# Fourth key tile of three head groups: sum on VectorE replaced by a matmul with ones, and new orders on every engine

## The diff under test

In groups 2 and 3 of batch 2 and group 0 of batch 3, VectorE adds only key tiles 1 and 2 to tile 0 (SUMMED is 2 there, 3 elsewhere). TensorE multiplies that sum with ones (DN) and then the block of tile 3 (DEN) into the same bank. In the diff's terms `parts` of such a group are tiles 0 and 3. ScalarE may overwrite a block once its sum, or its matmul with ones, is done. The semaphore of finished outputs becomes one for each batch. All five order lists, and the banks in TensorE's, are written anew; the number of all other units is the same.

```diff
+    SUMMED = {(b, g): TT - 1 for b in range(B) for g in range(GROUPS)}
+    SUMMED.update({(2, 2): 2, (2, 3): 2, (3, 0): 2})
...
+        for b in range(B):
+            for g in range(GROUPS):
+                parts[b, g] = [0] + list(range(SUMMED[b, g] + 1, TT))
...
+            def block_taken(b, g, kt):
+
+                if kt <= SUMMED[b, g]:
+                    act.wait_ge(sum_s.sem, sum_count(b, g, kt))
+                else:
+                    act.wait_ge(den_ps.sem, part_count(b, g, kt))
...
-                            act.wait_ge(sum_s.sem, sum_s.at(b, SUMS * (g - 1) + kt))
+                            block_taken(b, g - 1, kt)
...
-                    dve.wait_ge(den_ps.sem, den_ps.at(b, n + 1))
+                    dve.wait_ge(den_ps.sem, den_count(b, n))
...
-                elif kind == "DEN":
-                    if b == 0 and n == 0:
+                elif kind in ("DN", "DEN"):
+                    g, kt = (n // TT, n % TT) if kind == "DN" else (n, parts[b, n][-1])
+                    if b == 0 and g == 0 and kt == 0:
                         pe.wait_ge(ones_set.sem, 1)
-                    pe.wait_ge(sum_s.sem, sum_s.at(b, SUMS * (n + 1)))
+                    if kt == 0 and SUMMED[b, g]:
+                        pe.wait_ge(sum_s.sem, sum_count(b, g, SUMMED[b, g]))
+                    else:
+                        pe.wait_ge(exp_done.sem, exp_done.at(b, 2 * (TT * g + kt) + 2))
                     for j in range(HT):
-                        last = pe.matmul(dst[DK * j:DK * j + DK, :], ones[:, :], first_key[n % 2][:, j, :],
-                                         start=True, stop=True)
+                        last = pe.matmul(dst[DK * j:DK * j + DK, :], ones[:, :], probs(TT * g + kt)[:, j, :],
+                                         start=(kt == 0), stop=(kt == parts[b, g][-1]))
```

The head of TensorE's order, and the part from group 2 of batch 2 to group 0 of batch 3:

```diff
-Ka:0.0@7 Kb:0.0@7 XT:0.0@6 XT:0.1@5 XT:0.2@4 XT:0.3@7 Ka:0.1@6 Qa:0.0@5 Qb:0.0@5 Qa:0.1@4 B:0.0@0 Qb:0.1@4
+Ka:0.0@3 Kb:0.0@3 Ka:0.1@5 XT:0.0@3 XT:0.1@0 XT:0.2@7 XT:0.3@6 Ka:0.2@4 Kb:0.1@5 Qa:0.0@6 Qb:0.0@6 Kb:0.2@4
...
-PV:2.13@6 PV:2.14@6 PV:2.15@6 B:3.4@0 OP:2.0@4 DEN:2.3@6 B:3.5@0 OP:2.1@7 B:3.6@0 OP:2.2@5 B:3.7@0 OP:2.3@6
-B:3.8@0 PO:2.0@4 PO:2.1@7 PO:2.2@5 B:3.9@0 PO:2.3@6 MT:3.0@4 B:3.10@0 B:3.11@0 B:3.12@0 B:3.13@0 T:2.0@7 T:2.1@4
-S:3.0@0 S:3.1@2 S:3.2@0 S:3.3@2 PV:3.0@5 S:3.4@0 S:3.5@2 PV:3.1@5 S:3.6@0 S:3.7@2 PV:3.2@5 S:3.8@0 S:3.9@2
-PV:3.3@5 B:3.14@0 PV:3.4@6 DEN:3.0@5 B:3.15@0 T:2.2@5 T:2.3@7 S:3.10@0 S:3.11@2 MT:3.1@4 S:3.12@0 LG:2.0@5
+DEN:2.1@5 PV:2.10@3 S:2.24@0 S:2.25@6 Qb:3.1@2 S:2.26@0 DN:2.8@4 DEN:2.2@4 S:2.27@0 PV:2.11@3 PV:2.12@6 B:3.1@0
+S:2.28@4 Qa:3.2@7 S:2.29@4 Qb:3.2@7 S:2.30@4 PV:2.13@6 B:3.2@0 S:2.31@4 PV:2.14@6 DN:2.12@5 PV:2.15@6 B:3.3@0
+DEN:2.3@5 Qa:3.3@7 Ka:3.2@4 B:3.4@0 Kb:3.2@4 Qb:3.3@7 B:3.5@0 OP:2.0@4 B:3.6@0 PO:2.0@4 OP:2.1@5 B:3.7@0
+PO:2.1@5 Ka:3.3@7 B:3.8@0 MT:3.0@4 Kb:3.3@7 B:3.9@0 S:3.0@4 B:3.10@4 S:3.1@2 S:3.2@0 S:3.3@2 S:3.4@6 S:3.5@4
+B:3.11@0 PV:3.0@7 S:3.6@4 PV:3.1@7 B:3.12@0 S:3.7@4 OP:2.2@6 S:3.8@4 B:3.13@0 S:3.9@4 PO:2.2@6 PV:3.2@7 PV:3.3@7
+S:3.10@4 B:3.14@0 DN:3.0@6 DEN:3.0@6 S:3.11@4 B:3.15@0 T:2.0@7 OP:2.3@6 PO:2.3@6 S:3.12@4 PV:3.4@7 MT:3.1@3
```

VectorE's order over the same part:

```diff
-XTl:3.2 SUM:2.6 XTl:3.3 SCd:2.0 SUM:2.7 Ql:3.0 SCd:2.1 MX:3.0 SUM:2.9 MX:3.1 SUM:2.10 Kl:3.2 SUM:2.11 Kl:3.3
-SUM:2.13 SCd:2.2 SUM:2.14 MX:3.2 Ql:3.1 MX:3.3 SUM:2.15 MX:3.4 Ql:3.2 MX:3.5 Ql:3.3 MX:3.6 SCd:2.3 MX:3.7 NG:3.0
-MX:3.8 X1:2.0 X1:2.1 MX:3.9 S2:2.0 MX:3.10 S2:2.1 MX:3.11 M2:2.0 MX:3.12 X1:2.2 MX:3.13 S2:2.2 X1:2.3 S2:2.3
-M2:2.1 SUM:3.1 SUM:3.2 SUM:3.3 MX:3.14 SCd:3.0 MX:3.15 NG:3.1 SUM:3.5 GA:2.0 SUM:3.6 SUM:3.7 GD:2.0 SCd:3.1
+SUM:2.5 SCd:2.0 XTl:3.2 XTl:3.3 SUM:2.6 SUM:2.7 Ql:3.0 MX:3.0 SUM:2.9 SUM:2.10 SCd:2.1 Ql:3.1 SCd:2.2 SUM:2.13
+MX:3.1 SUM:2.14 MX:3.2 Ql:3.2 MX:3.3 SCd:2.3 MX:3.4 Kl:3.2 MX:3.5 Ql:3.3 MX:3.6 X1:2.0 MX:3.7 NG:3.0 X1:2.1
+MX:3.8 Kl:3.3 MX:3.9 S2:2.0 MX:3.10 S2:2.1 M2:2.0 MX:3.11 SUM:3.1 MX:3.12 SUM:3.2 MX:3.13 X1:2.2 MX:3.14 SCd:3.0
+MX:3.15 X1:2.3 NG:3.1 S2:2.2 S2:2.3 SUM:3.5 SUM:3.6 M2:2.1 SUM:3.7 SCd:3.1 SUM:3.9 SUM:3.10 SUM:3.11 SCd:3.2
```

More of the change, by code:

```diff
@@ L30 @@
[L30 to L34, removed]
@@ new lines @@
+B:0.0@0 Qa:0.1@7 Ka:0.3@6 B:0.1@0 Kb:0.3@6 Qb:0.1@7 B:0.2@0 Va:0.0@5 Vb:0.0@5 B:0.3@0 Va:0.1@4 Vb:0.1@4 B:0.4@0
+Va:0.2@7 Va:0.3@5 B:0.5@0 Vb:0.2@7 Vb:0.3@5 B:0.6@0 Qa:0.2@6 Qb:0.2@6 B:0.7@0 BO:0.0@4 Qa:0.3@2 B:0.8@4 Qb:0.3@2
+Ka:1.0@3 MT:0.0@0 B:0.9@4 Va:1.0@1 Kb:1.0@3 Va:1.1@0 S:0.0@6 Vb:1.0@1 S:0.1@2 B:0.10@4 Vb:1.1@0 S:0.2@2 Ka:1.1@1
+B:0.11@4 S:0.3@2 PV:0.0@0 Kb:1.1@1 S:0.4@6 Va:1.2@2 B:0.12@4 Vb:1.2@2 S:0.5@2 B:0.13@4 XT:1.0@1 S:0.6@2 PV:0.1@0
+S:0.7@2 S:0.8@6 S:0.9@4 PV:0.2@0 PV:0.3@0 S:0.10@6 B:0.14@0 S:0.11@4 Ka:1.2@7 S:0.12@4 Kb:1.2@7 B:0.15@0
@@ new lines @@
+S:0.13@4 PV:0.4@6 PV:0.5@6 PV:0.6@6 MT:0.1@1 DEN:0.0@2 S:0.14@4 S:0.15@0 Ka:1.3@3 S:0.16@4 Kb:1.3@3 S:0.17@0
+S:0.18@4 PV:0.7@6 DEN:0.1@1 PV:0.8@2 XT:1.1@0 S:0.19@4 S:0.20@6 Va:1.3@3 S:0.21@0 S:0.22@4 XT:1.2@6 PV:0.9@2
+S:0.23@0 XT:1.3@7 S:0.24@4 Vb:1.3@3 S:0.25@0 S:0.26@4 PV:0.10@2 PV:0.11@2 S:0.27@0 S:0.28@6 PV:0.12@4 DEN:0.2@5
+S:0.29@0 S:0.30@2 Qa:1.0@6 Qb:1.0@6 S:0.31@2 PV:0.13@4 PV:0.14@4 B:1.0@0 Qa:1.1@7 Qb:1.1@7 B:1.1@0 Qa:1.2@5
+PV:0.15@4 DEN:0.3@6 Qb:1.2@5 B:1.2@0 OP:0.0@4 OP:0.1@6 B:1.3@0 PO:0.0@4 PO:0.1@6 OP:0.2@7 PO:0.2@7 OP:0.3@4
@@ new lines @@
+B:1.4@0 PO:0.3@4 Qa:1.3@5 Qb:1.3@5 B:1.5@0 Ka:2.0@6 T:0.0@7 Va:2.0@4 B:1.6@0 Vb:2.0@4 T:0.1@7 Kb:2.0@6 B:1.7@0
+Ka:2.1@5 Kb:2.1@5 B:1.8@0 T:0.2@7 T:0.3@4 Va:2.1@6 B:1.9@0 Vb:2.1@6 LG:0.0@4 W1a:0.0@7 B:1.10@0 W1a:0.1@5
+W1b:0.0@7 W1b:0.1@5 W1a:0.2@3 GT:0.0@2 MT:1.0@1 B:1.11@4 W1b:0.2@3 Ka:2.2@2 GB:0.0@0 B:1.12@4 Kb:2.2@2 W1a:0.3@1
+GB:0.1@0 B:1.13@4 W1b:0.3@1 Va:2.2@0 GB:0.2@1 GB:0.3@6 Vb:2.2@0 W2a:0.0@5 B:1.14@0 W2a:0.1@4 S:1.0@6 W2b:0.0@5
+B:1.15@0 W2b:0.1@4 W2a:0.2@7 S:1.1@0 S:1.2@2 W2b:0.2@7 W2a:0.3@1 S:1.3@6 W2b:0.3@1 S:1.4@4 S:1.5@6 PV:1.0@3
@@ new lines @@
+S:1.6@4 S:1.7@0 S:1.8@6 PV:1.1@3 PV:1.2@3 PV:1.3@3 S:1.9@0 S:1.10@2 S:1.11@6 S:1.12@4 S:1.13@0 DEN:1.0@2
+PV:1.4@3 MT:1.1@7 S:1.14@4 Ka:2.3@2 S:1.15@4 Va:2.3@6 Kb:2.3@2 S:1.16@0 Vb:2.3@6 S:1.17@0 PV:1.5@3 S:1.18@0
+S:1.19@4 PV:1.6@3 S:1.20@6 S:1.21@0 S:1.22@4 PV:1.7@3 S:1.23@6 PV:1.8@1 DEN:1.1@2 S:1.24@4 XT:2.0@0 S:1.25@6
+PV:1.9@1 PV:1.10@1 S:1.26@4 PV:1.11@1 S:1.27@6 XT:2.1@0 PV:1.12@5 XT:2.2@2 XT:2.3@3 PV:1.13@5 DEN:1.2@4 S:1.28@6
+S:1.29@2 Qa:2.0@0 Qb:2.0@0 S:1.30@6 Qa:2.1@4 S:1.31@2 Qb:2.1@4 Qa:2.2@6 B:2.0@0 Qb:2.2@6 DEN:1.3@7 PV:1.14@5
@@ new lines @@
+PV:1.15@5 B:2.1@0 OP:1.0@7 OP:1.1@5 B:2.2@0 OP:1.2@4 PO:1.0@7 PO:1.1@5 B:2.3@0 PO:1.2@4 OP:1.3@6 PO:1.3@6
+Va:3.0@4 B:2.4@0 Qa:2.3@5 Qb:2.3@5 Vb:3.0@4 B:2.5@0 Va:3.1@7 T:1.0@6 Vb:3.1@7 B:2.6@0 Va:3.2@6 Vb:3.2@6 B:2.7@0
+T:1.1@4 Ka:3.0@5 T:1.2@7 Kb:3.0@5 B:2.8@0 T:1.3@4 Ka:3.1@6 Kb:3.1@6 B:2.9@0 LG:1.0@4 W1a:1.0@7 W1b:1.0@7
+W1a:1.1@2 W1a:1.2@3 W1b:1.1@2 B:2.10@4 GT:1.0@1 MT:2.0@0 W1b:1.2@3 GB:1.0@0 GB:1.1@2 B:2.11@4 W1a:1.3@1
+W1b:1.3@1 GB:1.2@2 GB:1.3@3 B:2.12@4 S:2.0@0 Va:3.3@2 Vb:3.3@2 S:2.1@0 S:2.2@6 W2a:1.0@5 S:2.3@0 W2a:1.1@4
@@ new lines @@
+S:2.4@6 B:2.13@0 W2b:1.0@5 W2b:1.1@4 B:2.14@0 W2a:1.2@5 W2b:1.2@5 XT:3.0@3 S:2.5@0 B:2.15@4 W2a:1.3@2 W2b:1.3@2
+S:2.6@6 S:2.7@4 PV:2.0@0 XT:3.1@1 S:2.8@6 S:2.9@4 S:2.10@2 PV:2.1@0 PV:2.2@0 MT:2.1@6 PV:2.3@0 S:2.11@4 S:2.12@6
+PV:2.4@2 PV:2.5@2 S:2.13@0 S:2.14@4 S:2.15@6 DEN:2.0@3 PV:2.6@2 S:2.16@0 S:2.17@6 XT:3.2@4 XT:3.3@3 PV:2.7@2
+S:2.18@0 S:2.19@4 Qa:3.0@3 S:2.20@0 S:2.21@6 Qb:3.0@3 Qa:3.1@2 B:3.0@4 S:2.22@0 PV:2.8@3 PV:2.9@3 S:2.23@0
+DEN:2.1@5 PV:2.10@3 S:2.24@0 S:2.25@6 Qb:3.1@2 S:2.26@0 DN:2.8@4 DEN:2.2@4 S:2.27@0 PV:2.11@3 PV:2.12@6 B:3.1@0
@@ new lines @@
+S:3.13@0 S:3.14@2 T:2.1@6 S:3.15@4 PV:3.5@7 PV:3.6@7 S:3.16@2 S:3.17@0 PV:3.7@7 S:3.18@2 S:3.19@0 S:3.20@2
+S:3.21@4 S:3.22@0 DEN:3.1@6 PV:3.8@3 S:3.23@4 S:3.24@6 PV:3.9@3 S:3.25@0 S:3.26@4 PV:3.10@3 PV:3.11@3 T:2.2@7
+T:2.3@2 S:3.27@0 PV:3.12@6 S:3.28@4 DEN:3.2@7 PV:3.13@6 S:3.29@0 S:3.30@4 S:3.31@2 LG:2.0@7 W1a:2.0@0 W1b:2.0@0
+W1a:2.1@2 W1b:2.1@2 W1a:2.2@3 W1a:2.3@4 W1b:2.2@3 W1b:2.3@4 GT:2.0@2 PV:3.14@6 DEN:3.3@3 PV:3.15@6 GB:2.0@2
+GB:2.1@3 GB:2.2@0 GB:2.3@1 OP:3.0@4 OP:3.1@5 PO:3.0@4 PO:3.1@5 OP:3.2@3 OP:3.3@0 PO:3.2@3 PO:3.3@0 W2a:2.0@1
@@ L69 @@
+W2a:2.1@3 W2b:2.0@1 T:3.0@7 W2b:2.1@3 T:3.1@0 W2a:2.2@1 T:3.2@2 T:3.3@6 W2b:2.2@1 W2a:2.3@7 LG:3.0@6 W1a:3.0@2
+W1b:3.0@2 W1a:3.1@0 W1b:3.1@0 W1a:3.2@4 GT:3.0@3 W2b:2.3@7 GB:3.0@2 GB:3.1@6 W1b:3.2@4 W1a:3.3@2 W1b:3.3@2
+GB:3.2@3 GB:3.3@4 W2a:3.0@0 W2a:3.1@3 W2a:3.2@1 W2b:3.0@0 W2b:3.1@3 W2b:3.2@1 W2a:3.3@4 W2b:3.3@4
 """
 ACT_ORDER = """
-PKh:0.0 CTh:0.0 CTh:0.1 CTh:0.2 CTh:0.3 Kh:0.0 PQh:0.0 PKh:0.1 PKs:0.1 PQh:0.1 PKh:0.2 NM:0.0 NM:0.1 NM:0.2
-NM:0.3 XTh:0.0 XTh:0.1 XTh:0.2 XTh:0.3 PQs:0.1 PKs:0.2 SM:0.0 PQh:0.2 PKh:0.3 PQs:0.2 Qh:0.0 PQh:0.3 PQs:0.3
@@ L93 @@
-EX:3.13 EX:3.14 EX:3.15 EX:3.16 GE:2.0 EX:3.17 LU:2.0 EX:3.18 EX:3.19 EX:3.20 GC:2.0 CO:3.1 EX:3.21 EX:3.22
-EX:3.23 OH:3.1 EX:3.24 EX:3.25 EX:3.26 CO:3.2 EX:3.27 EX:3.28 EX:3.29 EX:3.30 EX:3.31 LU:2.1 LU:2.2 CO:3.3
-OH:3.2 LU:2.3 GH:2.0 GH:2.1 OH:3.3 GH:2.2 GH:2.3 N2:3.0 N2:3.1 TH:3.0 TH:3.1 N2:3.2 N2:3.3 EC:2.0 TH:3.2 TH:3.3
```

(58 more changed lines are left out.)

140 lines of the change are left out of this document (41 added, 99 removed).

## The computation

```python
q, k, v = proj(_layernorm(x), Wq, bq), proj(ctx, Wk, bk), proj(ctx, Wv, bv)
scores = jnp.einsum('bhqd,bhkd->bhqk', q, k) / jnp.sqrt(jnp.float32(D_K))
p_attn = jax.nn.softmax(scores, axis=-1)
x = x + jnp.einsum('bhqk,bhkd->bhqd', p_attn, v) @ Wo.T + bo     # heads joined
xf = _layernorm(x)
top_gates, top_idx = jax.lax.top_k(xf @ Wg.T + bg, 2)            # 2 of 8 experts
h = gelu(jnp.einsum('nd,erd->enr', xf, W1))
eout = 2.0 * jnp.einsum('enr,edr->ned', h, W2)
x = x + jnp.sum(softmax(top_gates)[:, :, None] * chosen(eout, top_idx), axis=1)
```

## Baseline

| | us |
| --- | --- |
| median of 3 runs (lowest, highest) | 500.53 (499.76, 500.55) |
| the profiled execution's own time | 503.34 |
| its span on the slowest core, core 3 | 501.5 |
| spans of the eight cores | 493.3 to 501.5 |
| TensorE busy, whole span | 465.2 |
| VectorE busy, whole span | 394.3 |
| ScalarE busy | 291.5 |
| GpSimd busy | 214.6 |

### Profiler output for the unedited kernel

One profiled execution on the slowest core, in us unless ns is written; L12 is line 12 of the kernel. 1 busy time (PEld: TensorE's weight loads), 2 busy tenths in 40 slices (PEclk: granted clock), 3 DMA queues, 4 the chain that ended last, 5 costly groups with the idle time before them and its releaser, 6 DMA issues.

```text
span 501.5 us, 7356 instructions; the slowest of 8 cores (493.3 to 501.5 us)
## 1 busy us (share of the span) xinstructions
PE 465.2 (93%) x2676; PEld 177.3 (35%) x2676; DVE 394.3 (79%) x428; ACT 291.5 (58%) x396; POOL 214.6 (43%) x213
## 2 busy tenths in 40 slices
...
GB/s 220 235 136 301 106 165 48 1 65 5 96 111 63 2 1 85 102 128 1 65 63 38 29 1 86 16 49 0 88 98 6 0 0 3 1 2 0 50 37 84
DMA packets 30307, 32.43 MB, mean 65 GB/s; under 512 B 5424, under 2 KB 21936, under 8 KB 30272
## 3 DMA queue, kind: packets, MB, share of 16 engines
...
...
## 4 chain that ended last, share of the span: by engine, by line
PE 80%; DVE 9%; issue 4%; ACT 3%; DMA 1%; SPq 1%; POOL 1%; DVEq 0%; ACTq 0%; POOLq 0%
PE banks L908 17%; PE banks L909 15%; PE banks L910 15%; PE banks L1033 12%; PE banks L1043 11%; DVE maxima L834 5%; PE banks L1012 4%; PE banks L1051 2%; PE banks L974 2%; PE banks L1066 1%; DMA bk_col<-bk 1%; ACT shared L647 1%; DVE shared L850 1%; PE banks L1094 1%; SPq L400 0%
## 5 line engine op out<-in xcount | busy, mean ns | idle before, releaser
L834 DVE TENSOR_REDUCE maxima<-banks 128x4 f32<-128x2048 f32 x64 | 146.4, 2287 | 18.8 <-PE banks L1012 17.7
L647 ACT ACTIVATE shared<-banks 128x1024 f32<-128x1024 f32 x128 | 125.4, 1025 | 23.0 <-PE banks L1033 21.7
L850 DVE TENSOR_TENSOR shared<-shared 128x2048 f32<-128x2048 f32 x48 | 113.9, 2373 | 27.9 <-ACT shared L647 20.5
L1033 PE MATMUL banks<-q_stack,k_stack 97*128 97x512 f16 x256 | 74.3, 403 | 2.9 <-DVE maxima L834 2.0
L501 POOL TENSOR_TENSOR o_buf<-den_blocks,o_buf 128x512 f32<-128x512 f32 x16 | 33.3, 2084 | 89.7 <-DVE den_blocks L863 75.9
L1043 PE MATMUL banks<-shared,v_buf 128*32 128x512 f32 x512 | 68.0, 624 | 0.1
L1033 PEld LDWEIGHTS banks<-q_stack,k_stack 97*128 97x128 f16 x256 | 20.7, 100 | 62.7 <-ACT shared L647 35.4
L462 POOL TENSOR_TENSOR ln_tmp<-ln_tmp,minus_half 128x2 f32<-128x2 f32 (+1 forms) x36 | 18.2, 507 | 52.1 <-DVE ln_tmp L736 50.3
L1012 PE MATMUL banks<-k_buf,q_buf 32*128 32x512 f16 x256 | 26.5, 404 | 12.5 <-DVE maxima L834 11.6
L522 POOL TENSOR_TENSOR shared<-shared 128x512 f16<-128x512 f32 x12 | 13.7, 1155 | 48.0 <-ACT shared L713 48.0
L908 PE MATMUL banks<-ctxT_hi,wk_hi 128*128 128x512 f16 x64 | 26.0, 406 | 8.5 <-DVE ctxT_lo L814 8.5
...
## 6 DMA issues: line engine op xcount, KB each, us to landing
...
```

Source lines behind the costliest of these rows:

```text
L647: act.activation(probs(s)[:, 2 * pr:2 * pr + 2, :], banks[:, bank:bank + 2, :], ACT.Exp, scale=EXP_SCALE).then_inc(exp_done.sem, 1)
L834: dve.tensor_reduce(maxima[:, HT * g:HT * g + HT, qt], banks[:, bank:bank + HT, :], AX_X, ALU.max)\
L850: dve.tensor_tensor(probs(TT * g), probs(TT * g), probs(n), ALU.add).then_inc(sum_s.sem, 1)
L1033: last = pe.matmul(banks[:, bank + j, :], k_stack[0:STACK + 1, h, P * kt:P * kt + P], q_stack[0:STACK + 1, h, :], start=True, stop=True)
```

## Expected

TensorE was taken to bound the kernel except at the start and from 362 to 400 us, where VectorE did. Terms -5.5 + 1.6 - 2 - 1.5 - 0.5 = -7.9, shaded to -6.5, gave 494.0 us, range 488.0 to 501.0.

## Measured

New time over old: 0.9896, so faster.

The kernel now takes 495.1 us (median of 4 runs, 493.78 to 496.65) against 500.52 us before; the ratio is 0.9896 with a 95% interval of 0.9866 to 0.9927. The profiled execution took 495.16 us, its slowest core (core 5) spans 493.4 us, and the cores lie between 488.9 and 493.4 us.

The account below looks back on a forecast made before the run.

Parts of the forecast that it names:

- Where the kernel was bound: TensorE bounds nearly everywhere; in 362 to 400 us VectorE does, and TensorE waits 11.6 us in all for maxima.
- The step that failed: Late, around the maxima of batch 3: three sums fewer relieve VectorE by 7.1 us, 5.5 us of it on the path.
- the interleaving: Late in the program: mixing maxima and scores in the new order may win 0.5 us more, an estimate.
- 5.5 - 1.6 us that I counted: Three moved sums: 5.5 us won on VectorE's path, less 1.6 us for 12 more matmuls with ones on TensorE.
- The start: Near the start: a key projection ahead of the transposes fills perhaps 2 us of TensorE's 6.2 us wait.
- The clock: Late stretch: less idle time returns about 1.5 us, as part of the work at clock 0.50 runs at full.
- The way to the other side: Middle: new orders bring two or three 2.4 us waits while the late stall only moves; 504 us; slower had chance 0.15.
- shaded the sum: Whole kernel: the summed gain of 7.9 us was cut to 6.5, since shifted work can meet new waits.

## Looking back

### Why the prediction was right or wrong

The forecast was 494.0 us and the kernel took 495.1 us. The direction and the place of the gain were right; several terms of the sum were not, and their errors cancelled, so that the number came so close is partly luck. Of two further kernels one joins the old orders up to about 345 us with the new ones behind, the other the new with the old; ratios are to the kernel before on the same chip.

- **Where the kernel was bound: right.** I read that TensorE has nothing to give but at the start and from 362 to 400 us, where VectorE's maxima hold it up. From 340 to 400 us its idle time fell from 14.2 to 4.6 us (mean of the cores), and with only the late half of the orders and the moved sums taken over the kernel had a ratio of 0.986, against 0.9896 for the whole change (the intervals overlap). The reading was good up to 387 us, where VectorE was busy for 24.6 of 25 us; from 387 to 400 us it was busy for 9.3 of 13 only.
- **The main cause of the outcome is the moved sums and the new late order together.** With the early orders left old, the sums moved under the old late order gave a ratio of 1.003; the new late order with all sums kept (and the denominators a little later, so that TensorE didn't stand for them; this one on another chip) 0.999; both together 0.986. Neither pays alone. The new order packs VectorE (36.5 of 38 us from 362 to 400) and has scores, projections and output products for TensorE between the score blocks of the maxima; under it each 2.3 us sum taken off brings the last maxima forward by 2.5 to 3.0 us. Which part of the order does the packing was not taken apart: one stretch of the old order interleaved by hand, without the projections and output products in it, gave 1.0154.
- **The step that failed: "A sum is 2.37 us, so 7.1 us of VectorE in all, of which I count 5.5 on the path".** I took the relief for a gain of its own and the interleaving for 0.5 us more. With the sums moved alone VectorE's waits for TensorE's score blocks rose from 0.5 to 5.8 us, the first half's maxima of the last batch came no sooner (69.3 us behind the last ones of the batch before it, 68.5 before), and the kernel became 0.3% slower. VectorE, busy for 24.6 of 25 us, was bound by its partner's order as soon as its work was lighter. Under the new late order the same three sums made the difference from 0.999 to 0.986, about 6.4 us with their matmuls paid, more than the 5.5 - 1.6 us that I counted; the third sum lay on the path there in full.
- **The start gave nothing.** I expected 2 us from a projection put ahead of the transposes. The wait for the normalized x did go, but TensorE now starts at 12.8 instead of 8.5 us (core 3), as VectorE makes the low part of the first key weight later; idle time up to 50 us is 15.2 before and 15.1 after.
- **The clock gave more: by estimate up to 4.8 us instead of 1.5.** Busy time fell by 1.6 us with 3.2 us of work added. The granted clock from 362 to 400 us rose from 0.78 to 0.91 and from 13 to 50 us from 0.84 to 0.93 (means of the cores). Some of it may be the one execution that was profiled before, 2.8 us over its median. On one chip, with the sums moved and the early orders old in both, the new late orders alone brought TensorE's busy time from 458.4 to 456.1 us: 2.3 us by the clock in the late half.
- **The way to the other side came half true.** I had named new waits in the middle, where TensorE was never idle. They came: 5.5 us more idle time from 50 to 340 us. I had only shaded the sum by 1.4 us for them. With only the early orders new, the kernel had a ratio of 1.0143. The two joins don't add up to the whole, though: from 0.986 to 0.9896 the new early half costs about 1.8 us (on different chips, and the intervals overlap), alone it cost 7 us. A part of that may be the chip: the last maxima of the third batch were ready at 301.5 us with the old early orders and at 310.1 with the new ones where the two kernels were compared, at about 297.4 and 307.5 on the other chip (means of the cores), 8.6 us later against 10.1. The rest stays open.
